# A segmented linear-memory attention: the memory's updates as 64x64-tile products

**Profile.** The page is one execution under the profiler, slowest core; times in us unless marked ns, Lnnn a source line. Parts: engine busy times, 40 slices in busy tenths (PEclk is TensorE's granted clock), DMA queues, the critical chain, the costliest instruction groups (busy, mean ns, idle before and its releaser), DMA issues. The chain is left out here.

```text
span 1629.2 us, 45073 instructions
## 1 busy us (share of the span) xinstructions
PE 1590.3 (98%) x17772; PEld 1409.1 (86%) x17772; DVE 1156.2 (71%) x3580; ACT 962.7 (59%) x2101; POOL 747.3 (46%) x707
## 2 busy tenths in 40 slices
PE   7799999999999999999999999999999999998898
PEld 7699999999999999999999999999999998986555
DVE  7856767677767677676777677677767677778543
ACT  6566656666666666566655666556666566653231
POOL 5544445444444444444445444444444444452361
PEclk9999999999999999999999999999999999999999
DMA  7333343433333434334343433434333333559757
GB/s 267 97 114 123 103 143 100 141 120 120 121 122 117 125 113 126 118 125 132 105 144 95 137 124 102 142 103 140 119 119 122 121 118 112 174 195 286 222 92 220
DMA packets 106226, 220.75 MB, mean 135 GB/s; under 512 B 22288, under 2 KB 72864, under 8 KB 88992
## 3 DMA queue, kind: packets, MB, share of 16 engines
q0 software_dynamic: 21936, 140.00, 26.9%
q1 hardware_dynamic: 84048, 77.86, 16.0%
q10 hardware_dynamic: 32, 0.01, 0.0%
HBM read 193.44 MB, written 24.37 MB: 134 GB/s over the span
## 5 line engine op out<-in xcount | busy, mean ns | idle before, releaser
L728 POOL TENSOR_TENSOR att_lo<-expert_place,att_hi 128x512 fp32r<-128x512 f32 x128 | 164.9, 1303 | 245.9 <-ACT expert_place L932 245.9
L678 POOL TENSOR_TENSOR step_place<-step_place 128x512 f32<-128x512 f32 x128 | 163.7, 1279 | 217.5 <-PE bank_s L1764 133.5
L914 ACT ACTIVATE step_place<-chain_q,step_place 128x128 f32<-128x128 f32 x384 | 113.2, 368 | 231.2 <-DVE step_place L1189 231.2
L1688 PE MATMUL bank_p<-xt_hi,w_hi 128*128 128x256 f32 x1024 | 219.2, 296 | 4.4 <-DVE step_place L1176 4.4
L1688 PE MATMUL bank_p<-xt_hi,w_lo 128*128 128x256 f32 x1024 | 206.2, 283 | 0.0
L1688 PE MATMUL bank_p<-xt_lo,w_hi 128*128 128x256 f32 x1024 | 205.4, 282 | 0.0
L738 POOL DMA_DIRECT2D wo<-wo_parts x124 | 72.1, 581 | 270.9 <-PE bank_v L1820 265.7
L1820 PE MATMUL bank_v<-wo,att_hi 128*128 128x256 f32 x992 | 188.8, 288 | 0.6 <-DMA wo<-wo_parts 0.6
L1688 PEld LDWEIGHTS bank_p<-xt_hi,w_hi 128*128 128x128 f32 x1024 | 157.9, 191 | 23.7 <-issue 14.4
L1688 PEld LDWEIGHTS bank_p<-xt_hi,w_lo 128*128 128x128 f32 x1024 | 159.3, 192 | 0.0
L1688 PEld LDWEIGHTS bank_p<-xt_lo,w_hi 128*128 128x128 f32 x1024 | 158.5, 191 | 0.0
(11 more groups left out here) (259 smaller groups left out, 4470.2 us busy)
## 6 DMA issues: line engine op xcount, KB each, us to landing
wo<-wo_parts POOLq DMA_DIRECT2D x124, 1024.0 KB, 5.2
step_place<-beta_all SPq DMA_DIRECT2D x64, 256.0 KB, 3.3
expert_place<-in_L_ffn_w_dram SPq DMA_DIRECT2D x24, 512.0 KB, 7.0
expert_rows<-rows_place SPq DMA_DIRECT2D x136, 32.0 KB, 2.3
turned<-in_L_attn_x_dram SPq DMA_DIRECT2D x16, 256.0 KB, 3.9
rows_place<-in_L_attn_x_dram SPq DMA_DIRECT2D x256, 16.0 KB, 2.9
expert_sums<-rows_place SPq DMA_DIRECT2D x256, 16.0 KB, 2.8
x_normed_t<-turned SPq DMA_DIRECT2D x16, 256.0 KB, 2.1
```

Of the source, the lines that this page charges most:

```text
L678: nc.gpsimd.tensor_tensor(dl[seg][:, :, 0:DK], val[:, seg, :, :], beta_rows[:, :, :], ALU.mult).then_inc(s["vb_ready"], 1)
L728: nc.gpsimd.tensor_tensor(lo, copy, hi.bitcast(fp32), ALU.subtract).then_inc(s["att_split"], 1)
L914: ins = nc.scalar.activation(to[:, j, :], t[:, at:at + DK], ACT.Copy, scale=rd[:, seg, r:r + 1])
L1688: ins = mm(out, w[:, g, m, c, col], x[:, c, :, :], start=i == 0, stop=i == len(parts) - 1)
```

**Old kernel.**

| what | value |
| --- | --- |
| time, median of 3 runs (lowest to highest) | 1630.98 us (1628.47 to 1632.87) |
| the profiled execution, first to last instruction (span) | 1629.2 us |
| TensorE matmul (PE) busy | 1590.3 us (98%), 17772 instructions |
| TensorE weight load (PEld) busy | 1409.1 us (86%) |
| VectorE (DVE), ScalarE (ACT), GpSimd (POOL) busy | 1156.2 (71%), 962.7 (59%), 747.3 (46%) us |
| longest idle of PE in sum, by one cause | 7.4 us in 4 waits: scores, for L1207 on VectorE |
| mean granted TensorE clock | 0.996 |

**Reference program.**

```python
def step(carry, seg):                                # 32 segments in order, per sequence and head
    mem, z = carry
    qq, kk, vv = seg                                 # 64 x 128 each
    sigma_q = elu(qq) + 1.0
    scores = where(causal_mask, qq @ kk.T / scale, -inf)
    att_dot = softmax(scores) @ vv
    att_mem = sigma_q @ mem / (sigma_q @ z)
    sigma_k = elu(kk) + 1.0
    delta = vv - sigma_k @ mem / (sigma_k @ z)
    mem_new = mem + sigma_k.T @ delta                # the product that the change re-tiles
    z_new = z + sigma_k.sum(axis=-2)
    att = beta * att_mem + (1.0 - beta) * att_dot
    return (mem_new, z_new), att.reshape(SEG, H * DV) @ Wo
x = x + attention(layernorm(x)); x = x + moe(layernorm(x))
```

**Patch.** Each product of an update, 64 rows by 128 columns of the array, is split by key channels into two products of 64 rows by 64 columns. The first `turn` takes the diagonal pair of quarters of the array, the second the other pair. The quantities computed, the PSUM places and the waits are the same. 127 updates are affected; each now has 16 matmuls in the code where it had 8.

```diff
@@ def update(n, seg):
             for j in range(HG):
-                for b in range(B):
-                    ins = mm(change(b, j), ksig[ROWS[b], j, seg, :], dl[seg][ROWS[b], j, :],
-                             start=True, stop=True)
+                for turn in range(2):
+                    for b in range(B):
+                        part = ROWS[b if turn == 0 else 1 - b]
+                        ins = mm(change(b, j)[part, :], ksig[ROWS[b], j, seg, part],
+                                 dl[seg][ROWS[b], j, :], start=True, stop=True)
             ins.then_inc(s["upd_mm"], 1)
```

**After the run.** The edit saved 0.77% of the run time.

The kernel with the change takes 1617.43 us (median of four runs, 1614.89 to 1618.6), the kernel before took 1630.61 us beside it (four runs). The ratio is 0.9923 with a 95% interval of 0.9904 to 0.9941: 13.2 us, 0.8% faster. In the profiled execution TensorE's matmul busy time fell by 12.0 us and the span by 13.3 us; the busy times of VectorE, ScalarE and GpSimd moved by 1.3 us at most.

The account below looks back on a forecast made before the run. The prediction took TensorE to bound the main loop. Savings of 6 us at the updates' first steps and 9 us between update and `attend` made 15 us; less some for VectorE waits, it forecast 1618 us, range 1607 to 1632.

Parts of the forecast that it names:

- TensorE bounds the loop: Main loop: TensorE is busy 98% of the span, so what an update occupies on its sequence is paid almost in full.
- the steady part stays: Update from its second step to the next stage: 0.88 us, as in `attend`; 16 products four abreast stream as long as eight.
- the update's first step falls from 0.21 to 0.16 us: Start of each update: the smaller weight tile gives it `attend`'s first step, 0.05 us less on 127 updates, 6 us.
- 0.09 + 0.05 us go from 63 passages between update and attention: Update to `attend`: one shape on both sides saves 0.09 us across and 0.05 us on `attend`'s first step, 9 us over 63.
- some was taken off for waits on VectorE: TensorE running ahead: waits on VectorE come up and reduce the 15 us saving; no separate size given, forecast 1618 us.
- The way to slower: Update, `attend`, scores: instruction feeding too slow, eight steps grow from 0.11 to 0.13 us, about 1650 us; slower by over 0.3%: 0.11.

**Why the kernel became faster by 13 us, as forecast.**

The main cause: TensorE loses time wherever the tile shape changes from one product to the next, and the new kernel has one such place less in each of 63 loop steps, because the update now has the tile shape of the attention products that follow it (`attend`). A step is the time from the start of one group of products that run abreast to the start of the next. The step across, from the update's last group to the attention's first, fell from 0.20 to 0.11 us and the attention's first step from 0.16 to 0.10. The rest comes from a smaller first weight load, 0.05 us on each of 127 updates. Against 1630.61 us the kernel took 1617.43, a ratio of 0.9923 (0.9904 to 0.9941); 1618 us had been forecast.

Point by point:

- The forecast was that TensorE bounds the loop, so that what an update occupies is paid in full. It holds: the loop became 14.3 us shorter, and the span 13.3 us. The difference lies behind the loop's last scores, where only one update is changed and the time went from 173.3 to 174.4 us.
- It was that the steady part stays, because four abreast stream as many columns at a time as two abreast of twice the width. It holds: a step is 0.11 us before and after. So four abreast are not faster by themselves: with the split confined to the first three heads, which gives the update no neighbour of the same shape and adds a change of shape inside each of 127 updates, the kernel took 1646.07 us, slower than the 1629.96 of before.
- It was that the update's first step falls from 0.21 to 0.16 us, as at the attention products, which have the smaller weight tile: 6 us. It holds: the first step is 0.16 us, and the update that has no neighbour of its shape went from 1.10 to 1.05 us. At the head of the update the loads for the second step start 0.11 us behind those for the first with 128 columns and 0.06 us with 64, and the weight-load records are 188 and 133 ns long. The Trainium skill, page "TensorE: Matmul & The Clock Gate", section "LDWEIGHTS (loading the stationary operand)", gives a load time that goes with the number of columns, columns/1.2 in ns; by that page 64 columns fewer are an estimated 53 ns, and the trace agrees with 0.05 us. The records themselves are longer than the 107 and 53 ns that this figure gives; what agrees is the difference.
- It was that 0.09 + 0.05 us go from 63 passages between update and attention: 9 us. Measured were 0.09 + 0.06 us. With only these 63 updates split, the kernel took 1619.39 us, 10.6 us less than before; that number holds their first steps too, 63 times 0.05 us.
- From the sum of 15 us some was taken off for waits on VectorE that would come up as TensorE runs ahead. It holds, with two waits. The transposes of the rows behind the attention waited 3.6 us for VectorE's normalization where they had waited 2.8. And in 12 of the 63 steps the scores behind the attention start 0.15 us after VectorE's subtraction from the memory ends, 0.08 us later than without that wait, 0.9 us in sum; before, that subtraction had ended 0.27 us ahead of the scores. Together they are 1.7 us; the saved steps sum to 15.8 us and the loop gained 14.3. TensorE's other long waits on VectorE went either way: scores on the memory's write-back from 7.4 to 5.9 us, the projection on the key maps from 4.4 to 5.0.
- How much to take off, some 2 us, was not worked out, and the 1.1 us more behind the loop was not foreseen. That the forecast of 1618 us came within 1 us of 1617.43 is in part luck.
- The way to slower was that TensorE can't be fed fast enough through three stages of small products in a row. It did not come about: four matmul records and four weight loads pass in a step of 0.11 us, in the update as in the attention, and the scores behind them take 0.98 us before and after.

That the loss belongs to the tile shape and not to the waits at a stage's head is shown by the kernel with only the fourth head split: there the shape changes two steps before the attention, in the middle of an update and without a wait, and the 0.20 us step is found there, while update and attention together stay at 2.13 us. It took 1637.37 us against 1629.96, because the update without a neighbour of the same shape gets one change of shape more (1.10 to 1.25 us, 9.6 us on 64 updates), less 2.5 us that the transposes of the rows no longer waited.

**What to carry to other kernels.**

Where TensorE is busy all the time, look in its timeline for the step across at each change of tile shape, and count the changes: here one costs 0.09 us more on the step across, and 0.05 to 0.10 us on the step behind it. Give neighbouring stages the same tile shape, or put stages of one shape beside each other; splitting products brought only 0.05 us an update by itself, from the smaller first weight load, and a mixture of shapes within a stage made the kernel slower than before. A stage of the same work, shape and surroundings elsewhere in the same trace is a good price for the stage to be changed. Take off for waits that come up, and look for them also where no view of waits lists them: compare the end of the other engine's instruction with the start of the stage that needs it, in both traces.

**What was not expected of the hardware.**

The prediction had seen the cost of a change of shape only at the head of a stage, where waits stand as well. It is the same in the middle of an uninterrupted run of products: 0.20 to 0.21 us across, and weight loads idle for 0.17 us, 127 times more in the kernel whose updates have three heads split and the fourth whole. Twice as many matmuls and weight loads cost nothing in the steady part: 32 matmul records and as many weight loads in an update fitted into the same steps of 0.11 us as 16 did.
